# The values of four token tiles computed for all eight experts at once, in a GNN and attention kernel on one core

## The chip, the core and the metric

The kernel runs on one core of a Trainium2 chip. Its time is the device time of one execution in microseconds (us). The names of the engines are those of the profile: PE is TensorE (matmuls), PEld its loads of weights, DVE is VectorE, ACT is ScalarE, POOL is GpSimd, and SP is SyncE, which here only starts transfers. PEclk is the clock that PE was granted: 1.00 is 2.4 GHz and 0.50 is 1.2 GHz, and nothing lies between but means over a stretch.

## What is computed

A graph convolution over 1250 nodes of width 1024, then, after a layernorm, eight attention heads in which each token picks one of eight experts for its values and for its output. The part that the change touches:

```python
gates = sigmoid((x @ w_gate).reshape(b, n, HEADS, EXPERTS).transpose(0, 2, 1, 3))
sel = argmax(gates, axis=-1)
gm = one_hot(sel, EXPERTS) * gates
values = einsum('bhne,ehdk,bnd->bhnk', gm, value_experts, x)
sim = where(causal_mask, finfo.min, einsum('bhid,bhjd->bhij', q * SCALE, k))
out = einsum('bhij,bhjk->bhik', softmax(sim), values)
out = einsum('bhne,ehkd,bhnk->bhnd', gm, output_experts, out)   # summed over heads
```

## The kernel before

**Values.** The tokens are 10 tiles of 128. For one head, the values of all eight experts for a tile are a product of 128 tokens by 1024 by 512 columns (8 experts of 64). Each product of fp32 numbers is made of three matmuls over a high and a low part (`three`, L649 to L651). `values_tile(g, t)` is a turn: turns 0 to 4 take the tiles in pairs for the first four experts, turns 5 to 9 the same pairs for the last four. A turn is 2 tiles x 8 slices of 128 rows x 3 matmuls, 48 matmuls of 256 columns, into half a bank for each tile. `pick(g, t)` on DVE then multiplies the 512 columns by the one-hot choice of experts (L1956), and sums over four experts, into `v_raw` (L1962) in turns 0 to 4, and into `v_rest` (L1964) in turns 5 to 9, where a further addition (L1966) joins the two. Two banks alternate, so PE may be two turns ahead of `pick` at most.

**Weights.** A head's values have eight chunks of 128x512. Chunks 0 to 3 hold the first four experts, chunks 4 to 7 the last four. SP loads a chunk to one of four `raw` buffers. ACT copies it to `ring_hi` (`split_hi`, L546), and DVE subtracts that from it to `ring_lo` (`split_lo`, L561). The chunks of the output weights ("O") are split in the same order, by two instructions of 64 partitions on each engine (L543 and L544, L555 and L557). All of them pass through the same four `raw` buffers and 14 places of the ring, in one fixed order. `pe.wait_ge(chunk_lo, ...)` in `values_tile` holds PE until the chunk it needs has been split by DVE.

**Attention beside values.** While PE computes the values of head g+1 turn by turn, it also does the attention of head g between these matmuls: a row of `sim`, transposes of the probabilities (L1228) and products with the values (L1220, L1221). ACT and DVE do the softmax, one row of 128 tokens at a step. Their step i (`attention(g, beside)`, i from 0 to 10) belongs to PE's turn i-1. At the end of step i they split the chunks that the table `chunks_in_attention` names for i, every instruction in the order written. Step i on DVE also does `pick(g+1, i-2)`; at an even i, the transposed probabilities' low parts (`pT_lo`, L2008) stand around that pick: one ahead of it, the others behind. PE waits for the first two of them at its third and fourth step of the odd turns.

**Output.** After turn 9 PE computes the outputs of head g-1: 17 tiles of tokens sorted by expert (`y_tile`, L1499 and L1500) with the projections of the next head's queries and keys between them. It begins with `s_group`, transposes of the sorted rows (L1477), placed in turn 9 ahead of its last matmuls; ACT copies them (`s_hi`, L1124), DVE takes the low part (`s_lo`, L2069), and only then may the first `y_tile` start. During the output, ACT and DVE split the first chunks of the values of the head after next at the steps that `chunks_in_output` names.

There are 10 turns for head 0 alone, ten for head 1 beside the attention of head 0, and for each g from 1 to 6 ten turns beside attention g, followed by output g-1. The last attention and the last two outputs follow.

The lines of the two tables of splits before:

```python
return {0: ("V", g + 1, 4, 6), 1: ("V", g + 1, 6, 8), **queries, 4: ("O", g - 1, 0, 2), 5: ("O", g - 1, 2, 4),
        **{6 + i: ("O", g - 1, 4 + i, 5 + i) for i in range(4)}}
return {1 + i: ("V", h + 3, i, i + 1) for i in range(4)}      # chunks_in_output, h + 3 < HEADS
```

## Time and profile before

| | |
|---|---|
| median of three runs | 1476.03 us (1469.61 to 1477.78) |
| profiled execution, its own time | 1472.44 us |
| span of the profile | 1470.7 us |
| PE busy | 1283.2 us, 87% |
| DVE busy | 984.5 us, 67% |
| ACT busy | 628.6 us, 43% |
| mean granted clock of PE | 0.947 |

Matmuls are pipelined: one of 256 columns has a duration of 280 ns in the records, but the next starts well before it ends. So the cost of a matmul is read as the time from its start to the start of the next, and not from its duration.

### The profile page before, as it was taken

How to read it: one execution, taken by the hardware profiler on the slowest of the kernel's cores; microseconds unless marked ns; L12 is line 12 of the kernel's file. 1: busy time of each engine (PE TensorE's matmuls, PEld its weight loads, DVE VectorE, ACT ScalarE, POOL GpSimd, SP SyncE). 2: the span in 40 equal slices, each digit the busy share in tenths (PEclk: the TensorE clock that was granted, in tenths of full speed). 3: DMA queues.
4: the chain of work that ended last, by engine and by line, in shares of the span. 5: the costliest groups of instructions: out<-in, count | busy, mean ns of one | idle time of the engine just before them, and what ended most of it. 6: DMA issues, size and time to landing. Idle time of an engine off the chain costs nothing.

```text
span 1470.7 us, 24094 instructions
## 1 busy us (share of the span) xinstructions
PE 1283.2 (87%) x8179; PEld 1106.2 (75%) x8180; DVE 984.5 (67%) x1926; ACT 628.6 (43%) x1171; POOL 439.6 (30%) x528
## 2 busy tenths in 40 slices
PE   5678897998899999999999999999999999956744
PEld 4446575787699998987997998898899799834632
DVE  7676887877456665775875676686587667555633
ACT  4667686312311233444434444444443434344432
POOL 4355574000000002006205403601620640363336
PEclk9899999999999999999999999999999999976767
DMA  7000101131704002219417514721831851375428
GB/s 238 1 1 17 42 2 44 72 115 66 262 2 119 15 1 73 85 27 164 121 30 130 144 40 92 140 81 37 150 119 30 143 133 37 69 162 95 68 77 140
DMA packets 127279, 124.43 MB, mean 85 GB/s; under 512 B 99479, under 2 KB 99479, under 8 KB 125111
## 3 DMA queue, kind: packets, MB, share of 16 engines
q0 software_dynamic: 22144, 46.32, 17.9%
q1 hardware_dynamic: 105015, 76.56, 17.8%
q8 instruction: 70, 1.15, 0.3%
q14 instruction: 50, 0.41, 0.1%
HBM read 62.43 MB, written 90.69 MB: 104 GB/s over the span
## 4 chain that ended last, share of the span: by engine, by line
PE 61%; DVE 12%; issue 4%; DMA 2%; ACT 2%; POOL 1%; POOLq 0%; SPq 0%; DVEq 0%; ACTq 0%
PE bank L649 12%; PE bank L651 12%; PE bank L650 12%; PE bank L1346 5%; PE bank L1499 4%; PE bank L1500 4%; DVE rowstat L1983 2%; PE bank L1220 2%; PE bank L1443 2%; PE bank L1444 2%; DVE pT_lo L2008 2%; PE bank L1221 1%; PE bank L1228 1%; DVE picked L1956 1%; PE bank L1460 1%
## 5 line engine op out<-in xcount | busy, mean ns | idle before, releaser
L649 PE MATMUL bank<-ring_hi,xT_hi 128*128 128x256 f32 (+1 forms) x1440 | 452.4, 314 | 6.1 <-DVE y_own L2076 4.0
L651 PE MATMUL bank<-ring_hi,xT_lo 128*128 128x256 f32 (+1 forms) x1440 | 429.2, 298 | 0.0
L650 PE MATMUL bank<-ring_lo,xT_hi 128*128 128x256 f32 (+1 forms) x1440 | 428.5, 298 | 0.0
L649 PEld LDWEIGHTS bank<-ring_hi,xT_hi 128*128 128x128 f32 x1440 | 279.0, 194 | 17.9 <-issue 9.0
L651 PEld LDWEIGHTS bank<-ring_hi,xT_lo 128*128 128x128 f32 x1440 | 277.9, 193 | 7.4
L650 PEld LDWEIGHTS bank<-ring_lo,xT_hi 128*128 128x128 f32 x1440 | 279.0, 194 | 3.5
L868 POOL DMA_INDIRECT out_dram<-y_prob,tok x36 | 56.2, 1562 | 382.7 <-ACT y_prob L1131 372.4
L1040 ACT ACTIVATE pT_hi<-bank 128x512 fp32r<-128x512 f32 x120 | 71.6, 598 | 192.7 <-PE bank L1228 192.7
L1031 ACT ACTIVATE prob<-bank,rowstat 128x256 f32<-128x256 f32 (+4 forms) x80 | 72.1, 901 | 141.8 <-DVE rowstat L1987 138.1
L1983 DVE TENSOR_REDUCE rowstat<-bank 128x1 f32<-128x256 f32 (+4 forms) x80 | 76.3, 954 | 74.1 <-PE bank L1447 73.2
L2008 DVE TENSOR_TENSOR pT_lo<-bank,pT_hi 128x512 fp32r<-128x512 f32 x120 | 80.4, 686 | 40.9 <-ACT pT_hi L1040 40.4
L1707 DVE TENSOR_SCALAR onehot<-iota,now,key_offset 128x320 bf16<-128x320 f16 x320 | 98.5, 371 | 8.1 <-issue 5.7
L868 POOL DMA_INDIRECT out_dram<-y_own,tok x54 | 85.7, 1587 | 26.9 <-issue 13.7
L1220 PE MATMUL bank<-pT_hi,vv 128*128 128x256 f32 x240 | 70.2, 312 | 23.2 <-DVE pT_lo L2008 22.7
L844 POOL DMA_INDIRECT o_dram<-o_rows,row_at x80 | 81.5, 1019 | 24.5 <-issue 20.4
L801 POOL TENSOR_SCALAR dyn<-iota,pool_src 128x128 bf16<-128x128 f16 x92 | 59.4, 656 | 89.3 <-PE bank L1287 87.5
L1265 PE MATMUL bank<-onehot 128*128 128x320 bf16 x320 | 63.2, 309 | 25.4 <-DVE onehot L1707 12.0
L561 DVE TENSOR_TENSOR ring_lo<-raw,ring_hi 128x512 fp32r<-128x512 f32 x89 | 58.7, 689 | 37.5 <-ACT ring_hi L546 37.5
L649 PE MATMUL bank<-xT_hi,ring_hi 128*128 128x512 f32 (+3 forms) x216 | 78.7, 364 | 4.6 <-DVE ring_lo L561 4.0
L546 ACT ACTIVATE ring_hi<-raw 128x512 fp32r<-128x512 f32 x97 | 57.4, 626 | 55.7 <-DMA raw<-L_ffn_value_experts_dram 54.6
L1228 PE MATMUL bank<-ident,prob 128*128 128x128 f32 x480 | 75.5, 283 | 3.1 <-DVE prob L2002 3.1
L650 PE MATMUL bank<-xT_lo,ring_hi 128*128 128x512 f32 (+3 forms) x216 | 77.4, 358 | 0.0
(237 smaller groups left out, 2648.4 us busy)
## 6 DMA issues: line engine op xcount, KB each, us to landing
raw<-L_ffn_value_experts_dram SPq DMA_DIRECT2D x128, 128.0 KB
raw<-_ffn_output_experts_dram SPq DMA_DIRECT2D x128, 128.0 KB
o_dram<-o_sorted SPq DMA_DIRECT2D x8, 1096.5 KB, 7.2
o_sorted<-o_dram SPq DMA_DIRECT2D x8, 1096.5 KB, 5.3
h<-in_x_dram SPq DMA_DIRECT2D x9, 512.0 KB, 5.7
xres<-in_x_dram SPq DMA_DIRECT2D x9, 512.0 KB, 3.3
out_dram<-xres SPq DMA_DIRECT2D x9, 512.0 KB, 2.6
raw<-in_L_gnn_W_dram SPq DMA_DIRECT2D x16, 256.0 KB
```

The source lines that it names most:

```text
L649: return [pe.matmul(acc_ap, w_hi, m_hi_ap, start=start, stop=False), pe.matmul(acc_ap, w_hi, m_lo_ap, start=False, stop=False), pe.matmul( ...
L650: pe.matmul(acc_ap, w_hi, m_lo_ap, start=False, stop=False),
L651: pe.matmul(acc_ap, w_lo, m_hi_ap, start=False, stop=stop)]
L844: pool.indirect_dma_start(o_dram[h][:, :], bass.IndirectOffsetOnAxis(ap=row_at[:, t, h:h + 1], axis=0), rows_of(h)[:, t, :], None).then_in ...
L868: pool.indirect_dma_start(out[:, :], bass.IndirectOffsetOnAxis(ap=tok[:, h % 2, j:j + 1], axis=0), y_tile_of(h, j)[:, :], None, bounds_che ...
L1031: act.activation(prob[:, i % 2, 0:w], bank[:, 2:5, :].rearrange("p b c -> p (b c)")[:, 0:w], ACT.Exp, bias=rowstat[:, 0, i % 2:i % 2 + 1], ...
L1220: pe.matmul(o, vv[:, u, :], pT_hi[:, nj % 2, cols(jj, 2 * P)], start=u == 0, stop=False)
L1228: last = pe.transpose(bank[:, 5 + n % 2, (2 * jj + i) * P:(2 * jj + i + 1) * P], prob[:, i, cols(2 * k + jj)], ident[:, :])
L1346: last = pe.matmul(bank[:, 2 * (t % 2) + n, :], a[:, t % 2, u, :], of[:, u, cols(n, HALF)], start=(begin and u == 0), stop=(end and u == T ...
L1707: return dve.tensor_scalar(to, iota[:, :], of, key_offset[:, b:b + 1], ALU.subtract, ALU.is_equal)
L1983: dve.tensor_reduce(rowstat[:, 2, i % 2:i % 2 + 1], bank[:, 2:5, :].rearrange("p b c -> p (b c)")[:, 0:w], AX_X, ALU.max).then_inc(max_don ...
L2008: dve.tensor_tensor(pT_lo[:, n % 2, :], bank[:, 5 + n % 2, :], pT_hi[:, n % 2, :], ALU.subtract).then_inc(pT_lo_done, 1)
```

## The change

Six turns stay as they were in shape, four become whole tiles. `TURNS` lists for each turn the half (0 or 1, or 2 for whole) and the tiles. Tiles 2, 3, 4 and 5 each get a turn of 8 x 3 matmuls of 512 columns, of which 256 are read from one place of the ring and 256 from another; the pairs (0, 1), (6, 7) and (8, 9) go twice over 256 columns as before. Both halves of the weights are thus needed from turn 1 on, and the first four chunks are released in turn 7. `pick` sums over eight experts in a whole turn (64 columns for one tile). The addition of `v_rest` is left in turns 1, 8 and 9. Which four experts lie in which half changes with the head, so that the two places lie in the order of the experts.

```diff
+TURNS = [(0, (0, 1)), (1, (0, 1)), (2, (2,)), (2, (3,)), (2, (4,)), (2, (5,)), (0, (6, 7)), (0, (8, 9)), (1, (6, 7)),
+         (1, (8, 9))]
+def experts_from(h, half):
+    return HALF_EXPERTS * (half if h % 3 != 2 and h else 1 - half)
...
-            return {0: ("V", g + 1, 4, 6), 1: ("V", g + 1, 6, 8), **queries, 4: ("O", g - 1, 0, 2), 5: ("O", g - 1, 2, 4),
-                    **{6 + i: ("O", g - 1, 4 + i, 5 + i) for i in range(4)}}
+            return {0: ("V", g + 1, 4, 8), **queries, 4: ("O", g - 1, 0, 2), 5: ("O", g - 1, 2, 4),
+                    9: ("O", g - 1, 4, 6), 10: ("O", g - 1, 6, 8)}
...
-                return {1 + i: ("V", h + 3, i, i + 1) for i in range(4)}
+                return {4 + i: ("V", h + 3, i, i + 1) for i in range(4)}
...
-                half = t // 5
-                for side in range(2):
-                    tile = 2 * (t % 5) + side
+                half, tiles = TURNS[t]
+                for side, tile in enumerate(tiles):
                     for k in range(KT):
                         chunk = 4 * half + k // 2
-                        if attend and k % 2 == 0:
-                            attend(4 * side + k // 2)
-                        if t % 5 == 0 and side == 0 and k % 2 == 0:
+                        if attend and (half == 2 or k % 2 == 0):
+                            attend(k if half == 2 else 4 * side + k // 2)
+                        if t < 2 and side == 0 and k % 2 == 0:
                             pe.wait_ge(chunk_lo, chunk_number("V", g, chunk) + 1)
...
+                        if half == 2:
+                            low, high = sorted(slots_of("V", g)[4 * n + k // 2] for n in range(2))
+                            of = [w[:, low:high + 1:high - low, cols(k % 2, 2 * P)] for w in (ring_hi, ring_lo)]
+                            to = bank[:, t % 2, :].rearrange("p (n c) -> p n c", n=2)
...
-                if half == 0:
+                if half != 1:
                     dve.tensor_reduce(v_raw[:, two, :], of, AX_X, ALU.add).then_inc(value_done, 1)
```

Three places show how instructions move; the lines of the changed kernel are 9 to 16 higher for the same code. First, ACT at the last step of an attention, step 10, up to the start of the output. `prob` is the softmax of step 9, `oT` the copy at the end of step 10, 64x512 rows are output weights. Before:

```order
L1031 ACTIVATE prob,rowstat<-bank,rowstat 128x1280
L543 ACTIVATE ring_hi<-raw 64x512
L544 ACTIVATE ring_lo<-raw 64x512
L1040 ACTIVATE pT_hi<-bank 128x512 x5
L1050 ACTIVATE oT<-bank 128x256
L1124 ACTIVATE s_hi<-bank 128x512
```

And in the changed kernel, from the same softmax on:

```order
L1040 ACTIVATE prob,rowstat<-bank,rowstat 128x1280
L552 ACTIVATE ring_hi<-raw 64x512
L553 ACTIVATE ring_lo<-raw 64x512
L552 ACTIVATE ring_hi<-raw 64x512
L553 ACTIVATE ring_lo<-raw 64x512
L1049 ACTIVATE pT_hi<-bank 128x512 x5
L1059 ACTIVATE oT<-bank 128x256
L552 ACTIVATE ring_hi<-raw 64x512
L553 ACTIVATE ring_lo<-raw 64x512
L552 ACTIVATE ring_hi<-raw 64x512
L553 ACTIVATE ring_lo<-raw 64x512
L1133 ACTIVATE s_hi<-bank 128x512
```

Step 9 splits two chunks where it split one, and four instructions now stand between `oT` and `s_hi`, where none stood. Second, DVE at the same place. Before, from the scaling of `prob` of step 9:

```order
L2002 TENSOR_SCALAR prob<-prob,rowstat 128x1280
L555 TENSOR_TENSOR ring_hi<-raw,ring_hi 64x512
L557 TENSOR_TENSOR ring_lo<-raw,ring_lo 64x512
L2008 TENSOR_TENSOR pT_lo<-bank,pT_hi 128x512
L1956 TENSOR_TENSOR picked<-bank,top 128x512
L1964 TENSOR_REDUCE v_rest<-picked 128x128
L1966 TENSOR_TENSOR v_raw<-v_raw,v_rest 128x128
L2008 TENSOR_TENSOR pT_lo<-bank,pT_hi 128x512 x4
L2069 TENSOR_TENSOR s_lo<-bank,s_hi 128x512
```

And in the changed kernel, from the second of the chunks of step 9 on:

```order
L564 TENSOR_TENSOR ring_hi<-raw,ring_hi 64x512
L566 TENSOR_TENSOR ring_lo<-raw,ring_lo 64x512
L2024 TENSOR_TENSOR pT_lo<-bank,pT_hi 128x512
L1970 TENSOR_TENSOR picked<-bank,top 128x512
L1978 TENSOR_REDUCE v_rest<-picked 128x128
L1982 TENSOR_TENSOR v_raw<-v_raw,v_rest 128x128
L2024 TENSOR_TENSOR pT_lo<-bank,pT_hi 128x512 x4
L564 TENSOR_TENSOR ring_hi<-raw,ring_hi 64x512
L566 TENSOR_TENSOR ring_lo<-raw,ring_lo 64x512
L564 TENSOR_TENSOR ring_hi<-raw,ring_hi 64x512
L566 TENSOR_TENSOR ring_lo<-raw,ring_lo 64x512
L2085 TENSOR_TENSOR s_lo<-bank,s_hi 128x512
```

Four splits stand ahead of `s_lo` here too, and the first `pT_lo` has four splits ahead of it instead of two. Third, ACT at the start of an attention, steps 0 and 1, where 128x512 rows are chunks of the next head's values. Before:

```order
L1031 ACTIVATE prob,rowstat<-bank,rowstat 128x256
L1110 ACTIVATE o_rows_147<-bank 128x10x128
L546 ACTIVATE ring_hi<-raw 128x512 x2
L1031 ACTIVATE prob,rowstat<-bank,rowstat 128x256
L546 ACTIVATE ring_hi<-raw 128x512 x2
```

And in the changed kernel:

```order
L1040 ACTIVATE prob,rowstat<-bank,rowstat 128x256
L1119 ACTIVATE o_rows_147<-bank 128x10x128
L555 ACTIVATE ring_hi<-raw 128x512 x4
L1040 ACTIVATE prob,rowstat<-bank,rowstat 128x256
L1049 ACTIVATE pT_hi<-bank 128x512
```

All four chunks are split ahead of the second softmax row, and PE asks for the first of them at the start of turn 1 instead of turn 5.

## Rows read from the trace of the kernel before

**Rows 1.** The page: span, and each engine's busy time, share and instructions.

```profile
span 1470.7 us, 24094 instructions
...
PE 1283.2 (87%) x8179; PEld 1106.2 (75%) x8180; DVE 984.5 (67%) x1926; ACT 628.6 (43%) x1171; POOL 439.6 (30%) x528
```

**Rows 2.** Busy time by stretch: two periods of a head, and two short stretches.

```profile
core 0: us, PE busy (x) PEld busy (x) DVE busy (x) ACT busy (x) POOL busy (x), PEclk, DMA share, GB/s
689.70:811.10 121.40, 116.06 (x823) 105.99 (x823) 84.87 (x145) 52.57 (x92) 37.84 (x30) 1.00 0.45 96
...
1053.80:1176.70 122.90, 117.50 (x823) 107.49 (x824) 84.89 (x145) 52.37 (x92) 37.46 (x30) 0.99 0.45 96
...
470.70:473.90 3.20, 3.20 (x17) 3.20 (x16) 1.05 (x5) 0.56 (x2) 0.00 (x0) 0.50 0.04 9
1054.40:1057.80 3.40, 3.40 (x18) 3.40 (x18) 0.53 (x1) 0.00 (x0) 2.79 (x3) 0.52 0.99 158
```

**Rows 3.** PE in order of time, value matmuls; start, duration, line.

```profile
419.98 0.28 PE L649 MATMUL bank<-ring_hi,xT_hi 128*128 128x256 f32 x1
...
425.74 0.28 PE L649 MATMUL bank<-ring_hi,xT_hi 128*128 128x256 f32 x1
```

**Rows 4.** PE in order of time: first of six matmuls of 512 columns, and what follows.

```profile
380.17 0.39 PE L649 MATMUL bank<-xT_hi,ring_hi 128*64 128x512 f32 x1
...
381.54 0.28 PE L649 MATMUL bank<-xT_hi,ring_hi 128*64 128x256 f32 x1
```

**Rows 5.** DVE groups by shape: busy, mean ns.

```profile
L1962 DVE TENSOR_REDUCE v_raw<-picked 128x128 f32<-128x512 f32 x40 | 43.2, 1080 | 1.4
L1966 DVE TENSOR_TENSOR v_raw<-v_raw,v_rest 128x128 f32<-128x128 f32 x40 | 11.7, 292 | 1.4
L1983 DVE TENSOR_REDUCE rowstat<-bank 128x1 f32<-128x512 f32 x16 | 10.9, 684 | 3.0 <-PE bank L1447 3.0
```

**Rows 6.** PE's waits in time order in one period; [idle before, releaser].

```profile
838.94 0.39 PE L1220 MATMUL bank<-pT_hi,vv 128*128 128x256 f32 x1 [0.66 <-DVE pT_lo L2008]
...
873.21 0.39 PE L1220 MATMUL bank<-pT_hi,vv 128*128 128x256 f32 x1 [0.68 <-DVE pT_lo L2008]
...
890.43 0.39 PE L1220 MATMUL bank<-pT_hi,vv 128*128 128x256 f32 x1 [0.57 <-DVE pT_lo L2008]
...
898.42 0.49 PE L1499 MATMUL bank<-ring_hi,s_hi 128*128 x1 [0.94 <-DVE s_lo L2069]
```

**Rows 7.** ACT in order of time, steps 9 and 10.

```profile
883.27 0.62 ACT L543 ACTIVATE ring_hi<-raw 64x512 fp32r<-64x512 f32 x1
883.91 0.63 ACT L544 ACTIVATE ring_lo<-raw 64x512 fp32r<-64x512 f32 x1
...
895.65 0.39 ACT L1050 ACTIVATE oT<-bank 128x256 f32<-128x256 f32 x1 [1.78 <-PE bank L1221]
896.81 0.60 ACT L1124 ACTIVATE s_hi<-bank 128x512 fp32r<-128x512 f32 x1 [0.77 <-PE bank L1477]
```

**Rows 8.** DVE in order of time, steps 9 and 10.

```profile
885.93 0.69 DVE L557 TENSOR_TENSOR ring_lo<-raw,ring_lo 64x512 fp32r<-64x512 f32 x1
887.06 0.69 DVE L2008 TENSOR_TENSOR pT_lo<-bank,pT_hi 128x512 fp32r<-128x512 f32 x1 [0.44 <-ACT pT_hi L1040]
...
897.44 0.69 DVE L2069 TENSOR_TENSOR s_lo<-bank,s_hi 128x512 fp32r<-128x512 f32 x1 [2.84 <-ACT s_hi L1124]
```

**Rows 9.** PE at the start of turn 1, and DVE's splits there.

```profile
819.84 0.36 PE L649 MATMUL bank<-ring_hi,xT_hi 128*128 128x256 f32 x1
...
820.06 1.32 DVE L561 TENSOR_TENSOR ring_lo<-raw,ring_hi 128x512 fp32r<-128x512 f32 x2 [3.41 <-ACT ring_hi L546]
```

**Rows 10.** PE's waits ahead of the slow stretches; [idle before, releaser].

```profile
469.87 0.35 PE L1443 MATMUL bank<-kh_st,q_st 128*128 128x256 f32 x1 [1.85 <-ACT prob L1031]
...
1051.65 0.49 PE L1499 MATMUL bank<-ring_hi,s_hi 128*128 x1 [0.91 <-DVE y_own L2076]
...
1053.85 0.36 PE L649 MATMUL bank<-ring_hi,xT_hi 128*128 128x256 f32 x1 [1.01 <-DVE y_own L2076]
```

More of the change, by code:

```diff
@@ L508, in load_chunks @@
                     to = to.rearrange("p (n e c) -> p n e c", n=2, e=HALF_EXPERTS)
-                    first = HALF_EXPERTS * (k // 4)
+                    first = experts_from(h, k // 4)
                     for n in range(2):
@@ L1408, in values_tile @@
                     pe.wait_ge(y_dve, CAP * (g - 2) - 1)
-                half = t // 5
-                for side in range(2):
-                    tile = 2 * (t % 5) + side
+                half, tiles = TURNS[t]
+                for side, tile in enumerate(tiles):
                     for k in range(KT):
                         chunk = 4 * half + k // 2
-                        place = slots_of("V", g)[chunk]
-                        if attend and k % 2 == 0:
-                            attend(4 * side + k // 2)
-                        if t % 5 == 0 and side == 0 and k % 2 == 0:
+                        if attend and (half == 2 or k % 2 == 0):
+                            attend(k if half == 2 else 4 * side + k // 2)
+                        if t < 2 and side == 0 and k % 2 == 0:
                             pe.wait_ge(chunk_lo, chunk_number("V", g, chunk) + 1)
-                        last = three(pe, bank[:, t % 2, cols(side, 2 * P)], xT_hi[:, k, cols(tile)], xT_lo[:, k, cols(tile)],
-                                     ring_hi[:, place, cols(k % 2, 2 * P)], ring_lo[:, place, cols(k % 2, 2 * P)],
-                                     k == 0, k == KT - 1)[-1]
-                        if t % 5 == 4 and side == 1 and k % 2 == 1:
+                        if half == 2:
+                            low, high = sorted(slots_of("V", g)[4 * n + k // 2] for n in range(2))
+                            of = [w[:, low:high + 1:high - low, cols(k % 2, 2 * P)] for w in (ring_hi, ring_lo)]
+                            to = bank[:, t % 2, :].rearrange("p (n c) -> p n c", n=2)
+                        else:
+                            of = [w[:, slots_of("V", g)[chunk], cols(k % 2, 2 * P)] for w in (ring_hi, ring_lo)]
+                            to = bank[:, t % 2, cols(side, 2 * P)]
+                        last = three(pe, to, xT_hi[:, k, cols(tile)], xT_lo[:, k, cols(tile)], *of, k == 0, k == KT - 1)[-1]
+                        if t in (7, 9) and side == 1 and k % 2 == 1:
                             last.then_inc(chunk_used, 1)
-                if t % 5 < 4:
+                if t not in (7, 9):
                     last.then_inc(values_pe, 1)
@@ L1951, in pick @@
                     sums_sent(dve, g - 3, (5,))
-                half, two = t // 5, slice(2 * (t % 5), 2 * (t % 5) + 2)
-                first = g * EXPERTS + HALF_EXPERTS * half
-                hot = top[:, two, first:first + HALF_EXPERTS].unsqueeze(3).broadcast_to([P, 2, HALF_EXPERTS, DH])
-                mul = picked[:, t % 2, :].rearrange("p (t e c) -> p t e c", t=2, e=HALF_EXPERTS)
-                dve.tensor_tensor(mul, bank[:, t % 2, :].rearrange("p (t e c) -> p t e c", t=2, e=HALF_EXPERTS), hot,
+                half, tiles = TURNS[t]
+                two = slice(tiles[0], tiles[-1] + 1)
+                count = EXPERTS // len(tiles)
+                first = g * EXPERTS + (experts_from(g, half) if half < 2 else 0)
+                hot = top[:, two, first:first + count].unsqueeze(3).broadcast_to([P, len(tiles), count, DH])
+                mul = picked[:, t % 2, :].rearrange("p (t e c) -> p t e c", t=len(tiles), e=count)
+                dve.tensor_tensor(mul, bank[:, t % 2, :].rearrange("p (t e c) -> p t e c", t=len(tiles), e=count), hot,
                                   ALU.mult).then_inc(picked_done, 1)
@@ L1964, in pick @@
                     dve.tensor_reduce(v_rest[:, t % 2, :, :], of, AX_X, ALU.add).then_inc(rest_done, 1)
-                    dve.wait_ge(rest_done, 5 * g + t - 4)
+                    dve.wait_ge(rest_done, 3 * g + max(t - 6, 1))
+                    if t == 1:
+                        dve.wait_ge(value_done, n)
                     dve.tensor_tensor(v_raw[:, two, :], v_raw[:, two, :], v_rest[:, t % 2, :, :], ALU.add).then_inc(value_done, 1)
```

6 lines of the change are left out of this document (3 added, 3 removed).

## The prediction

> **What bounds the kernel now.** The page comes first: PE is busy for 87% of the span and DVE for 67% [rows 1]. That is a mean over stages, so the next view is the busy time by stretch. From 560 to 1290 us the program repeats itself with a period of 121.4 us, in which PE is busy 116.1 us and DVE 84.9 [rows 2]. One period is ten turns of values beside an attention, and one output. PE bounds it, and the other engines matter only where PE waits for them.
>
> PE in order of time then gives the price of its instructions. From one value matmul of 256 columns to the 48th after it, a whole turn, it takes 5.76 us, 0.120 us each, though each has a duration of 0.28 [rows 3]. Six of 512 columns take 1.37 us, 0.228 each [rows 4]. So 512 columns cost nearly twice 256 columns: the gain to be had from wider matmuls is the 0.012 us between 0.240 and 0.228.
>
> Last come PE's waits. Within a period they are short and always at the same places: 0.66, 0.68 and 0.57 us for the second `pT_lo` of turns 3, 7 and 9, and 0.94 us for `s_lo` ahead of the first tile of the output [rows 6]. At these places PE and the pair ACT and DVE arrive almost together. Whatever is added there to ACT or DVE goes straight into the span.
>
> **What the change gives.**
> - Four turns of a head have 24 matmuls of 512 columns in place of 48 of 256: 24 x (0.240 - 0.228) = 0.28 us per turn, 9.0 us for 32 turns [rows 3, 4]. The trace has no matmul that reads 512 columns in two pieces. From below, it may cost the 0.240 us of its two pieces, and the gain is nothing; I take 0.228, as each piece is still 256 columns in a row, the length of today's reads.
> - A part of it is given back at once. In turns 3 and 5 the second `pT_lo` is reached three steps into the turn, and PE waits there for a chain on DVE that starts with the turn. Three steps of three matmuls gain 0.1 us and then wait 0.1 us longer: 0.2 us in each of 7 attentions, 1.4 us in all.
> - The addition to `v_raw` (0.29 us, [rows 5]) is left out in two turns of ten, 5 and 6. The one in turn 6 is done between the first and second `pT_lo` of turn 7, on which PE waits for 0.68 us [rows 6]. It gives 0.3 us in 7 attentions, 2.1 us.
> - The sum over experts has 64 outputs of eight in place of 128 of four, from the same 512 numbers. The group has a mean of 1080 ns, and the other reduction of 512 columns 684 ns [rows 5]. The whole turns lie between, or at either. I take 1080, because the numbers added are still 64 columns apart, as in the first and not the second; the other end, 0.4 us in two picks per attention that PE waits for, is worth 5.6 us and goes into the range.
>
> Together these give 9.0 - 1.4 + 2.1 = 9.7 us.
>
> **What the moved splits take.** These are three places, in order of their size.
>
> *The end of step 10.* In the changed order ACT does four halves of output chunks between `oT` and `s_hi`, and DVE four ahead of `s_lo`. Now ACT starts `oT` at 895.65, is then idle until PE's transposes are done, and starts `s_hi` at 896.81; DVE starts `s_lo` at 897.44 and has been idle for 2.84 us [rows 7, 8]. Work put there would hide in this idle time if it could begin early, but it stands behind `oT`, which waits for PE's last product of the attention. The first half starts about 0.29 us after `oT` does (they overlap a little: 0.1 of the 0.39), at 895.94, and takes 0.62; one follows another at 0.64 (883.27 to 883.91, the second half of the same chunk) [rows 7]. ACT is through after 4 x 0.64 at 898.5, and `s_hi` ends at 899.1. DVE starts on the first half at 896.56. Its halves take 0.69 us and a gap of 0.025, 0.715 together: four end at 899.42. `s_lo` starts there instead of at 897.44, 1.97 us later. PE waits for it 0.94 us already [rows 6], so nothing covers it: 1.97 x 6 outputs = 11.8 us.
>
> *The end of step 9.* One chunk more stands ahead of the first `pT_lo` of turn 9: 2 x 0.715 = 1.43 us on DVE. Before it the last half ends at 886.62, `pT_lo` starts at 887.06, so 0.44 us of idle time take their part, and the addition that step 9 no longer has takes 0.33 (0.29 and its gap). What is left is 0.66. The next `pT_lo` moves by as much, and PE waits for that one today [rows 6, 8]: 0.65 x 6 = 3.9 us.
>
> *The start of turn 1.* Now PE starts the values of turn 1 at 819.84 without a wait. DVE's first low part of chunks 4 and 5 starts at 820.06, after ACT's `o_rows`, and takes 0.69 of the 1.32 for two [rows 9]. PE follows a result of DVE at 0.29 us (`s_lo` ends at 898.13, PE starts at 898.42, [rows 6, 8]), thus at 821.04: 1.2 us lost. The other three chunks follow at under 0.7 us, while PE takes six matmuls, 0.72 us, for each, so there is no second wait. In the period with g = 1, PE comes later, behind a slow stretch, and I count nothing; 1.2 x 5 = 6.0 us.
>
> The chunks moved from steps 1, 6, 7 and 8 leave DVE and ACT earlier there, where PE waits for neither, and I count nothing for it. In the output the four splits at tiles 1 to 4 move to tiles 4 to 7. DVE is idle for 36.5 of a period's 121.4 us [rows 2], and no wait of PE stands before the last two tiles. With that cover gone it would cost at most the four splits of 0.69, 2.8 us per output.
>
> **The clock.** PE's waits can cost more than their length. Behind a wait of 1.85 us [rows 10] the granted clock is 0.50 from 470.7 to 473.9. After the pair of 0.91 and 1.01 us at 1051 to 1054 it is 0.52 up to 1057.8, and the period that holds this pair is 122.90 us instead of 121.40 [rows 2, 10]. The period before, with the same two waits, stays at 1.00. A fall costs 1.5 us there. The new wait ahead of the output is 0.94 + 1.97 = 2.9 us in one piece, longer than the waits that had a fall behind them. I count one fall for each: 6 x 1.5 = 9.0 us. The 1.2 us at turn 1 are shorter than those, and I count none.
>
> **The sum.** 11.8 + 3.9 + 6.0 + 9.0 - 9.7 = +21.0 us. The profiled execution took 1472.4 us, which gives 1493.4. It lies 3.6 us under the median of the three runs; I add half of that, 1495 us, against 1476.0: slower by 1.3%.
>
> The Trainium skill, in "TensorE: Matmul & The Clock Gate", section "Back-to-back issue gap", has a rule for the gap of a lone matmul at full clock: columns over 2.4 GHz and 2.5 ns. By it 256 columns are 109 ns and 512 are 216, and a pair saves 2.5 ns instead of 12: an estimate by that page is 1.9 us for the 768 pairs, 7.1 less than 9.0, and the sum would be about 1502. The trace does not agree on the 256 columns (120 ns in place of 109).
>
> **Rivals.**
> - *The wide matmuls gain nothing.* A matmul that reads two places costs two of 256 columns, 0.240 us. For it: no row shows such a read. Against it: pieces of 256 columns in a row are what every value matmul reads now. The sum loses 9.0 and gets back the 1.4: 1495 + 7.6 = 1503 us. The rule of the page just named would give nearly this.
> - *The clock also falls at turn 1.* The wait of 1.2 us stands 2 us behind the 64-column products of `turn_rows`. For it: the pair of 0.91 and 1.01 was enough. Against it: no lone wait of 1 us is followed by a slow stretch. Five falls, 7.5 us: 1502 us.
> - *The clock doesn't fall at the output.* The wait of 2.9 us may lie so that it does nothing, as the same pair did in one period and not in the other. 1495 - 9 = 1486 us.
> - *The splits of step 10 stay off the path* (the faster side). If ACT and DVE do them before PE's last product, the place being the 1.78 us for which ACT is idle ahead of `oT` and the 2.84 us of DVE ahead of `s_lo`, the 11.8, the 9.0 and the 3.9 fall away. It decides from about 3.4 us of hiding in a period (21.0 over six), half of it the clock. What is left is 6.0 - 9.7 = -3.7: 1470 us, and 1465 with the short reduction. Against it: both engines work in written order, and `oT` is written ahead of the splits.
>
> **How the numbers follow.** The forecast has a chance of 0.50, the two at 1502 and 1503 us 0.18 together, the one at 1486 with its mixtures (some of six falls) 0.20, and the faster side 0.12. The range is from 1479 to 1507: down to no fall of the clock and the short reduction (1486 - 5.6 = 1480), up to both upper rivals in part. What a measurement can tell from no change is about 0.5%, 7.4 us. The faster side splits in two: 0.05 faster (under 1468.6), 0.07 within. Slower by more than 0.5% is 0.88.
>
> **What would show it.** In the changed kernel's profile: value matmuls of 512 columns at 0.228 us from start to start; a PE wait at turn 1 of about 1.2 us for `ring_lo`; 1.2 instead of 0.57 us at the second `pT_lo` of turn 9, or the two first ones together; 2.9 us ahead of the first output tile for `s_lo`; a granted clock near 0.5 behind it, six times, as from 1054.4 to 1057.8 [rows 2]; a period of about 125.5 us (121.4 + 1.97 + 0.65 + 1.2 + 1.5, less 1.2 of gains). The prediction is wrong if the wait ahead of the output stays near 1 us, or if the halves of step 10 are found ahead of `oT`.

## The result and the profile after

The changed kernel takes 1489.8 us (median of four runs, 1487.8 to 1492.9). The kernel before, run beside it, takes 1472.8 (four runs, 1469.1 to 1477.8). The ratio is 1.0117 with a 95% interval of 1.0088 to 1.0146: slower, by 17.0 us between the medians. The profiled execution took 1490.65 us, 18.2 more than the profiled one of before.

PE's own work is hardly changed: 1281.1 us busy in place of 1283.2, at a mean granted clock of 0.946 in place of 0.947. Span and engines from the page of the changed kernel:

```profile
span 1488.9 us, 22550 instructions
...
PE 1281.1 (86%) x7412; PEld 1065.6 (72%) x7412; DVE 979.2 (66%) x1910; ACT 629.8 (42%) x1171; POOL 440.8 (30%) x528
```

So the loss lies in when PE works. The busy time by stretch (columns as in [rows 2]) shows four periods. The last two rows are stretches behind PE's wait ahead of the output, one in the first of these periods and one in the second:

```profile
685.18:810.93 125.75, 117.29 (x728) 102.08 (x728) 84.28 (x143) 52.65 (x92) 37.68 (x30) 0.99 0.44 92
810.93:935.06 124.13, 115.67 (x728) 100.76 (x728) 84.24 (x143) 52.73 (x92) 37.72 (x30) 1.00 0.45 95
935.06:1063.13 128.07, 118.74 (x727) 102.85 (x728) 84.42 (x143) 52.95 (x92) 37.73 (x30) 0.97 0.44 92
1063.13:1193.90 130.77, 120.41 (x727) 104.84 (x728) 84.51 (x143) 52.96 (x92) 38.10 (x30) 0.96 0.44 92
...
776.40:779.60 3.20, 3.20 (x11) 2.72 (x10) 2.31 (x5) 1.39 (x3) 1.14 (x1) 0.50 0.08 17
901.00:904.20 3.20, 3.20 (x16) 2.66 (x17) 3.13 (x6) 1.69 (x3) 0.01 (x1) 1.00 0.38 86
```

The second period has a clock of 1.00 throughout, like the same period before, and can be compared with it instruction by instruction:

```profile
811.16:932.51 121.35, 115.98 (x823) 105.93 (x824) 84.90 (x145) 53.17 (x93) 37.48 (x30) 1.00 0.46 97
```

124.13 less 121.35 is 2.78 us that has nothing to do with the clock. The first period differs from the second by a stretch at half clock, at 776.4: 1.62 us. I call these slow stretches; the last two periods hold more of them. In PE's order of time, that undisturbed period reads (start, duration, line, [idle before, releaser]):

```profile
820.61 0.38 PE L658 MATMUL bank<-ring_hi,xT_hi 128*128 128x256 f32 x1 [0.75 <-DVE ring_lo L570]
...
828.81 0.48 PE L658 MATMUL bank<-ring_hi,xT_hi 128*128 128x512 f32 x1
...
834.37 0.39 PE L1455 MATMUL bank<-kh_st,q_st 128*128 128x512 f32 x1
...
839.51 0.38 PE L1229 MATMUL bank<-pT_hi,vv 128*128 128x256 f32 x1 [0.72 <-DVE pT_lo L2024]
...
872.87 0.39 PE L1229 MATMUL bank<-pT_hi,vv 128*128 128x256 f32 x1 [0.35 <-DVE pT_lo L2024]
...
888.27 0.36 PE L1229 MATMUL bank<-pT_hi,vv 128*128 128x256 f32 x1 [0.34 <-DVE pT_lo L2024]
...
890.80 0.39 PE L1229 MATMUL bank<-pT_hi,vv 128*128 128x256 f32 x1 [0.68 <-DVE pT_lo L2024]
...
900.95 0.49 PE L1511 MATMUL bank<-ring_hi,s_hi 128*128 x1 [3.10 <-DVE s_lo L2085]
```

The wait of 0.94 us of [rows 6] is now 3.10, that of 0.57 in turn 9 has become two of 0.34 and 0.68, and one of 0.75 is new at turn 1. The waits of turn 3 (0.66) and turn 7 (0.68) are 0.72 and 0.35; turn 5 waits 0.35 in both kernels, which [rows 6] leave out. Subtracting each place's time from the start of its own period gives how late the changed kernel is there:

| place | late by, us | step | forecast |
|---|---|---|---|
| start of turn 1's values | 1.00 | +1.00 | +1.2 |
| start of turn 6, after the four whole turns | 0.25 | -0.75 | -0.9 |
| start of turn 9 | -0.10 | -0.35 | -0.3 |
| `s_group` | 0.60 | +0.70 | +0.65 |
| first tile of the output | 2.76 | +2.16 | +1.97 |
| end of the period | 2.78 | +0.02 | 0 |

Over the five periods from 562 us on, the changed kernel loses 1.1, 4.3, 2.8, 6.7 and 7.9 us, and 1.0 more from there to the end, the sixth period included: 23.9. It comes to 562 us 5.7 earlier than the kernel before, and 18.2 is what is left.

### The profile page after: what moved, and what is told of

Its sections match the earlier page's. It is cut to its first block, busy times and chain, and to the rows that moved or that the text cites. A ratio compares the mean times of both kernels' runs of the same rounds, so it can differ in the third digit from the quotient of the medians.

```text
span 1488.9 us, 22550 instructions
## 1 busy us (share of the span) xinstructions
PE 1281.1 (86%) x7412; PEld 1065.6 (72%) x7412; DVE 979.2 (66%) x1910; ACT 629.8 (42%) x1171; POOL 440.8 (30%) x528
## 3 DMA queue, kind: packets, MB, share of 16 engines
q1 hardware_dynamic: 105015, 76.56, 17.4%
## 4 chain that ended last, share of the span: by engine, by line
PE 49%; DVE 18%; issue 6%; DMA 6%; ACT 2%; POOL 1%; SPq 0%; POOLq 0%; DVEq 0%; ACTq 0%
PE bank L658 9%; PE bank L659 9%; PE bank L660 9%; PE bank L1355 5%; DMA raw<-L_ffn_value_experts_dram 4%; PE bank L1511 4%; DVE rowstat L1999 3%; PE bank L1512 3%; PE bank L1229 2%; DVE picked L1970 2%; DVE pT_lo L2024 2%; DVE ring_hi L564 2%; PE bank L1455 2%; PE bank L1456 1%; PE bank L1230 1%
## 5 line engine op out<-in xcount | busy, mean ns | idle before, releaser
L658 PE MATMUL bank<-ring_hi,xT_hi 128*128 128x256 f32 (+1 forms) x1184 | 406.8, 344 | 13.1 <-DVE ring_lo L570 7.0
L660 PE MATMUL bank<-ring_hi,xT_lo 128*128 128x256 f32 (+1 forms) x1184 | 383.3, 324 | 0.0
L659 PE MATMUL bank<-ring_lo,xT_hi 128*128 128x256 f32 (+1 forms) x1184 | 383.0, 324 | 0.0
L658 PEld LDWEIGHTS bank<-ring_hi,xT_hi 128*128 128x128 f32 x1184 | 228.1, 193 | 33.4 <-issue 8.8
L660 PEld LDWEIGHTS bank<-ring_hi,xT_lo 128*128 128x128 f32 x1184 | 227.0, 192 | 17.3
L659 PEld LDWEIGHTS bank<-ring_lo,xT_hi 128*128 128x128 f32 x1184 | 227.9, 193 | 10.8
```

The costliest lines, as they stand in the source:

```text
L658: return [pe.matmul(acc_ap, w_hi, m_hi_ap, start=start, stop=False), pe.matmul(acc_ap, w_hi, m_lo_ap, start=False, stop=False), pe.matmul( ...
L659: pe.matmul(acc_ap, w_hi, m_lo_ap, start=False, stop=False),
L660: pe.matmul(acc_ap, w_lo, m_hi_ap, start=False, stop=stop)]
```

## The experiments

All edits are to the changed kernel unless another is named. Those on one chip share runs of the kernel before, and each ratio is to that kernel. Its medians are 1472.8, 1469.5, 1472.4 and 1469.1 us in the four groups of runs: the result, the first four experiments, the next three, the last two. The changed kernel was run in the first group alone. So a few us between kernels of different groups say little, and such differences are read from the traces, place by place.

**The splits of steps 9 and 10 earlier.** If they cost what the terms say, moving them away brings back the waits of before.

```diff
-                    9: ("O", g - 1, 4, 6), 10: ("O", g - 1, 6, 8)}
+                    8: ("O", g - 1, 4, 6), 9: ("O", g - 1, 6, 7)}
...
-                return {4 + i: ("V", h + 3, i, i + 1) for i in range(4)}
+                return {1: ("O", h, 7, 8), **{4 + i: ("V", h + 3, i, i + 1) for i in range(4)}}
```

> The changed kernel with the output chunks 4 to 7 split at step 8 (two), step 9 (one) and tile 1 of the output (one), in place of two at step 9 and two at step 10. Theory (the four splits between oT and s_hi cost 2.2 us, a chunk more at step 9 costs 0.7 us in turn 9, and the wait of 3.1 us brings a fall of the clock of 1.5 us): the wait ahead of the first output tile is 0.9 to 1.0 us again in all six periods, no slow stretch stands behind it, the period is about 121.3 us, and the kernel takes 1490 - 6 x 2.9 - 9 = 1463 us. Rival A (the slow stretches come from the 512 column turns or from elsewhere, not from this wait): 1490 - 17 = 1473 us with slow stretches still there. Rival B (the work only moves: the halves at step 8 delay the softmax of row 9, or the one at tile 1 delays the first output tiles): over 1478 us, with a new wait in turn 9 or at tiles 1 to 3.

Measured: 1470.4 us, before 1469.5, ratio 0.9994 (0.9976 to 1.0012). The whole loss is gone, though the turns are the changed ones. The waits ahead of the outputs are 0.93 to 0.96 us in all six, none with a slow stretch behind. PE in order of time, and two stretches:

```profile
892.84 0.49 PE L1511 MATMUL bank<-ring_hi,s_hi 128*128 x1 [0.94 <-DVE s_lo L2085]
...
1065.70 0.39 PE L658 MATMUL bank<-ring_hi,xT_hi 128*128 128x256 f32 x1 [2.12 <-DVE ring_lo L570]
```

```profile
681.75:803.72 121.97, 115.86 (x728) 100.69 (x728) 84.20 (x143) 52.75 (x92) 38.22 (x30) 1.00 0.44 94
770.00:773.40 3.40, 3.40 (x19) 2.78 (x18) 3.33 (x6) 2.67 (x5) 0.55 (x1) 1.00 0.00 0
```

It missed the expected 1463 by 7 us. Slow stretches appear at 804, 927 and 1050 us, behind the pair of waits of 0.9 and 1.0 us that ends an output (the pair of [rows 10]), and one at 1067, behind the 2.12 us shown: four of about 1.5. The expectation had left the two that the changed kernel has behind such waits, at 1063 and 1080, so two more than expected make 3 us of the 7. ACT also waits eight times for a value chunk that has not landed, 6.4 us in all, as it does twice (4.1 us) in the changed kernel. The rest was not followed up. So the moved splits were the loss, but a fall of the clock taken away at one place can turn up at the next.

**The splits of turn 1 ahead of `o_rows`.** ACT's four `split_hi` of step 0 are placed ahead of its copy `o_rows`.

```diff
-                    if i == 0 and g:
-                        rows_part(g - 1, 5)
                     if i in beside:
                         split_hi(...)
+                    if i == 0 and g:
+                        rows_part(g - 1, 5)
```

> The changed kernel with ACT's four splits of value chunks at step 0 written ahead of its copy of the rows (o_rows) instead of behind it. Theory (PE waits at turn 1 because the splits stand behind o_rows, which waits for PE's turn_rows, while ACT is idle for 2.4 us before it): the wait of 0.75 us at turn 1 is gone in five periods, with the late start of the first matmul 1.0 us each: 1490 - 5 = 1485 us. Rival (the loads of these chunks land too late, as in two periods of the changed kernel, where one chunk cost 0.7 and 1.8 us more): ACT then waits ahead of o_rows, PE's first transposes of turn 1 come later, and the time stays at 1488 to 1492 us.

Measured: 1484.6 us, ratio 1.0110 (1.0072 to 1.0148). The median is the expected one, but it shows no gain: the ratio of the changed kernel, 1.0117, lies inside this interval. The trace does show it. The wait of turn 1 is gone in four periods of five; the fifth has 1.20 us, behind a chunk that landed late. In a period without a late chunk PE starts turn 2 16.3 us after the period's start, as in the kernel before, and in the changed kernel 17.4. The wait ahead of the output stays. Two rows of PE's order of time:

```profile
695.23 0.39 PE L658 MATMUL bank<-ring_hi,xT_hi 128*128 128x256 f32 x1 [1.20 <-DVE ring_lo L570]
...
773.74 0.50 PE L1511 MATMUL bank<-ring_hi,s_hi 128*128 x1 [3.10 <-DVE s_lo L2085]
```

**Only the two tables, with the turns of before.** The kernel before with the changed tables and nothing else. What it loses is the price of the moved splits where the turns are those of before.

```diff
-            return {0: ("V", g + 1, 4, 6), 1: ("V", g + 1, 6, 8), **queries, ...,
-                    **{6 + i: ("O", g - 1, 4 + i, 5 + i) for i in range(4)}}
+            return {0: ("V", g + 1, 4, 8), **queries, ..., 9: ("O", g - 1, 4, 6), 10: ("O", g - 1, 6, 8)}
...
-                return {1 + i: ("V", h + 3, i, i + 1) for i in range(4)}
+                return {4 + i: ("V", h + 3, i, i + 1) for i in range(4)}
```

> The kernel before, all turns as they were, with the places of the splits of the changed kernel alone (value chunks 4 to 7 at step 0, output chunks 4 to 7 at steps 9 and 10, value chunks at tiles 4 to 7 of the output). Theory (the loss comes from the places of the splits): turn 9 takes 1.0 us more, the wait ahead of the output is 3.0 us, with a fall of the clock of 1.5 us: 4.6 x 6 = 27 us over 1473, 1500 us, slower than the changed kernel, since the gains of the turns are missing. No wait at turn 1, which needs the first half alone. Rival (the loss comes from needing both halves of the weights at turn 1, or from the whole turns themselves): within 5 us of 1473.

Measured: 1510.7 us, ratio 1.0284 (1.0253 to 1.0316), some 10 us above what was expected, and 14 when it is counted from the kernel before beside it. PE's order of time has the waits of steps 9 and 10 at the forecast size, and one that was not foreseen:

```profile
777.92 0.36 PE L1220 MATMUL bank<-pT_hi,vv 128*128 128x256 f32 x1 [0.68 <-DVE pT_lo L2008]
780.46 0.39 PE L1220 MATMUL bank<-pT_hi,vv 128*128 128x256 f32 x1 [0.68 <-DVE pT_lo L2008]
790.61 0.79 PE L1499 MATMUL bank<-ring_hi,s_hi 128*128 x1 [3.10 <-DVE s_lo L2069]
...
840.35 0.50 PE L1443 MATMUL bank<-kh_st,q_st 128*128 128x512 f32 x1 [0.81 <-ACT prob L1031]
```

```profile
791.00:794.40 3.40, 3.40 (x11) 2.71 (x11) 2.19 (x4) 1.19 (x2) 0.10 (x1) 0.50 0.29 67
827.73:955.20 127.47, 118.01 (x824) 107.23 (x824) 85.03 (x145) 53.12 (x93) 37.77 (x30) 0.99 0.44 93
```

In five periods PE waits 0.81 us in turn 1 for a `prob` that stands behind all four `split_hi` on ACT: 4 us. The wait of 3.10 us has a slow stretch behind it in all six periods, four of them of double length (6.8 us): four times 1.5, 6 us. Together these are 10 us; the other 4 stay open. For the same reason the 21 us between this kernel and the changed one are not the gain of the turns alone. In the changed kernel there is no such wait behind the 0.75 us for which PE was held at that turn's start; that the one takes the place of the other is argued, not tested.

**The whole turns in narrow matmuls.** The whole tiles stay, each read as two pieces of 256 columns in 48 matmuls.

```diff
-                for side, tile in enumerate(tiles):
+                for side, tile in enumerate(tiles if half < 2 else 2 * tiles):
-                        if attend and (half == 2 or k % 2 == 0):
-                            attend(k if half == 2 else 4 * side + k // 2)
+                        if attend and k % 2 == 0:
+                            attend(4 * side + k // 2)
-                            low, high = sorted(slots_of("V", g)[4 * n + k // 2] for n in range(2))
-                            of = [w[:, low:high + 1:high - low, ...] ...]
+                            slot = sorted(slots_of("V", g)[4 * n + k // 2] for n in range(2))[side]
+                            of = [w[:, slot, ...] ...]
```

> The changed kernel with the four whole turns made of 48 matmuls of 256 columns again (first the one half of the experts for the tile, then the other), everything else as changed. Theory (a matmul of 512 columns costs 0.228 us and two of 256 0.240): 0.28 us more for each of 32 turns, less what PE waits for anyway: 1490 + 7.6 = 1497 us, and turn 2 takes 5.83 us between its rows of sim instead of 5.56. Rival (a pair saves only 2.5 ns at full clock, as the Trainium skill's rule for the gap in TensorE: Matmul & The Clock Gate has it): 1490 + 1.9 = 1492 us.

Measured: 1500.4 us, ratio 1.0208 (1.0190 to 1.0225): 10.6 above the changed kernel by the medians. A turn of 48 narrow matmuls lasts 5.82 us from its first to the row of `sim` behind it, where the 24 wide ones took 5.56 (828.81 to 834.37 above). PE in order of time:

```profile
839.96 0.36 PE L658 MATMUL bank<-ring_hi,xT_hi 128*128 128x256 f32 x1
...
845.78 0.40 PE L1455 MATMUL bank<-kh_st,q_st 128*128 128x512 f32 x1
```

So the first rival, that wide matmuls gain nothing, falls. The turn gives 0.26 to 0.27 us, 8.5 in 32 turns. Against the kernel before, this kernel is 1.10 us late behind turn 1 and still 1.10 at the start of turn 6, where the changed kernel is 0.25 late: the four turns alone make the difference, 0.85 us in an attention, close to the theory. What the times show beyond it is mostly the clock: before 695 us the profiled execution of this kernel has four slow stretches more, by their length, than that of the changed one (two around 76 us, one at 472, one at 660), 6.5 us.

**Both moves together.** If the two prices are independent, so are the two repairs.

> Both edits of the first two runs on the changed kernel: output chunks 4 to 7 split at step 8 (two), step 9 (one) and tile 1 of the output (one), and ACT's value splits at step 0 ahead of o_rows. Theory (the two waits are separate and add up): the median of 1470 of the first edit less 1.0 us in five periods, 1465 us, with 0.94 us ahead of the output and no wait for ring_lo at turn 1 where the chunks have landed. Rival (late loads of the value chunks, which cost one to three waits in the first edit's profile, now hold ACT ahead of o_rows): 1469 us or more, with PE waiting for ring_lo or for o_rows at turn 1.

Measured: 1465.1 us, before 1472.4, ratio 0.9950 (0.9933 to 0.9967). This is faster than the kernel before by 0.5%. One period, in which ACT waited 3.35 us for a late chunk, and ACT's waits for value chunks from 600 to 1300 us (total, count, longest):

```profile
804.61:925.45 120.84, 115.64 (x727) 100.67 (x728) 84.55 (x143) 52.65 (x92) 38.53 (x30) 1.00 0.46 98
```

```profile
ACT ring_hi L555 <- DMA raw<-L_ffn_value_experts_dram: 17.5, 6, 4.9
```

None of this profile's periods from 682 us on is free of both late chunks and slow stretches. The next kernel, which differs only in when the output splits its value chunks, has one:

```profile
1049.42:1169.77 120.35, 115.12 (x727) 100.56 (x728) 84.08 (x143) 52.62 (x92) 37.36 (x30) 1.00 0.47 97
```

That is 1.00 us less than the 121.35 of before, and it can be placed. PE is ahead of the kernel before by 0.26 us behind turn 2, 0.45, 0.74 and 0.85 behind turns 3, 4 and 5, by 1.20 after the `pT_lo` of turn 7, and by 1.00 at the end. So it is the changed turns and the addition left out that win here, once the splits are out of PE's way.

**The late chunks, from two sides.** A value chunk can be loaded only when a `raw` buffer is free, so chunks 4 to 7 land a time after the last split of the output. Two kernels split chunks 0 to 3 earlier. The first is the kernel with both moves, with these at tiles 2 to 5; the second is the changed kernel with them at tiles 1 to 4, as before the change.

```diff
-                return {1: ("O", h, 7, 8), **{4 + i: ("V", h + 3, i, i + 1) for i in range(4)}}
+                return {1: ("O", h, 7, 8), **{2 + i: ("V", h + 3, i, i + 1) for i in range(4)}}
```

> As the run with both edits, and the value splits in the output at tiles 2 to 5 in place of 4 to 7, so that the loads of the value chunks 4 to 7, which wait for these splits, start some 5 us earlier. Theory (these loads land late because they start late, among the scatters of the output that fill the DMA engines): no wait of ACT for a value chunk at step 0 in any of the periods, 2 to 3 us less than the run with both edits, 1463 us. Rival (they land late because the DMA engines are full whenever they start): the same time as the run with both edits and as many late chunks.

```diff
-                return {4 + i: ("V", h + 3, i, i + 1) for i in range(4)}
+                return {1 + i: ("V", h + 3, i, i + 1) for i in range(4)}
```

> The changed kernel with the value splits in the output at tiles 1 to 4, as in the kernel before, and nothing else. Theory (late value chunks at turn 1 of two periods cost 0.7 and 1.8 us and one fall of the clock of 1.5 us, because their loads start late): these go, 1490 - 4 = 1486 us; the waits of 0.75 us at turn 1 and 3.1 us ahead of the output stay. Rival (chunks 2 and 3 are loaded only after the splits at step 10, and have not landed at tiles 3 and 4, so that ACT and DVE stand still in the output and PE waits there for its tiles): 1490 us or more, with a wait of PE for y tiles behind tile 2.

Measured: 1464.3 us for the first, ratio 0.9954 (0.9937 to 0.9970), the same as the kernel with both moves. Its chunks still came late, so the theory of this run missed and its rival's signs came; that full DMA engines are the cause is not shown by them. ACT's waits there:

```profile
ACT ring_hi L555 <- DMA raw<-L_ffn_value_experts_dram: 13.8, 5, 5.4
```

And 1489.0 us for the second, ratio 1.0112 (1.0085 to 1.0138), where 1486 was expected. It has no late chunk at all in these periods, and still takes the time of the changed kernel. But its four runs range from 1484.6 to 1490.4, and the traces of the two kernels say more than the medians. Four periods, of this kernel and of the changed one:

```profile
688.18:1192.32 504.14, 470.33 (x2908) 409.14 (x2909) 337.14 (x569) 211.23 (x368) 150.15 (x117) 0.98 0.45 93
```

```profile
685.18:1193.90 508.72, 472.12 (x2908) 410.54 (x2909) 337.46 (x569) 211.28 (x368) 151.23 (x117) 0.98 0.44 93
```

This kernel is 4.6 us shorter here, one slow stretch less included, as its theory had it (4). It was 3.0 us behind already at 562 us, before the first split that was moved. So late chunks do cost PE what it waits for them, and it is the medians that are too coarse for it. Why they come late isn't found: the kernel before has none in its profile either, but the two tables alone have none with their splits at tiles 4 to 7.

**All tiles from 2 on whole.** Eight whole turns in place of four, with the last four output chunks split in the output and every value chunk released at the end of turn 9.

```diff
-TURNS = [(0, (0, 1)), (1, (0, 1)), (2, (2,)), ..., (2, (5,)), (0, (6, 7)), (0, (8, 9)), (1, (6, 7)), (1, (8, 9))]
+TURNS = [(0, (0, 1)), (1, (0, 1))] + [(2, (t,)) for t in range(2, TILES)]
```

> From the run with both edits: tiles 2 to 9 all whole (eight turns of 24 matmuls of 512 columns), tiles 0 and 1 in two halves in turns 0 and 1. All eight value chunks are released at the end of turn 9, so the output chunks 4 to 7 are split at tiles 0 to 3 of the output. Theory (each turn made whole gives 0.28 us, turns 7 and 9 give 0.1 us of it back, and an addition less between the pT_lo of turn 9 gives 0.3 us): 1465 - 9 + 1.4 - 2 = 1455 us, value matmuls of 512 columns at 0.23 us. Rival (the chain of the four raw buffers: output chunks split later hold back the loads of the value chunks, which then land late at tiles 4 to 7 and at turn 1): 1465 us or more, with waits of ACT for value chunks above 20 us in the periods.

Measured: 1489.0 us, ratio 1.0134 (1.0108 to 1.0160): the rival of this run was right. An undisturbed period lasts 119.06 us, 1.3 less than the 120.35 above, but few are undisturbed: the chunks, released all at once after turn 9, land late. A period, then waits of ACT and of PE (total, count, longest):

```profile
687.58:806.64 119.06, 114.24 (x632) 94.90 (x632) 83.03 (x141) 52.37 (x91) 37.48 (x30) 1.00 0.43 93
```

```profile
ACT ring_hi L554 <- DMA raw<-L_ffn_value_experts_dram: 47.4, 15, 12.7
...
PE bank L1512 <- ACT y_own L1141: 13.4, 2, 9.4
...
PE bank L659 <- DVE ring_lo L569: 11.2, 4, 3.6
```

**Steps 8 and 9.** The changed kernel with the four chunks one step earlier each, so that step 9 still splits two, and step 10 none. It parts the price of step 10 and its clock from that of turn 9.

```diff
-                    9: ("O", g - 1, 4, 6), 10: ("O", g - 1, 6, 8)}
+                    8: ("O", g - 1, 4, 6), 9: ("O", g - 1, 6, 8)}
```

> The changed kernel with the four output chunks at steps 8 and 9, two each, in place of steps 9 and 10: step 9 has as much to split as in the changed kernel, step 10 nothing, and the output has no output chunk. Theory (step 9 costs 0.7 us in turn 9 for itself, step 10 2.2 us and the fall of the clock): the two waits of pT_lo in turn 9 stay (0.3 and 0.7 us), the wait ahead of the output is 0.94 us without a slow stretch behind it: 1490 - 6 x 2.2 - 9 = 1468 us. Rival (both losses come from step 10's splits, or the two chunks at step 8 delay the softmax of row 9 into turn 9): 1463 us, or over 1472 us with a wait for prob at the start of turn 9.

Measured: 1474.8 us, ratio 1.0037 (1.0017 to 1.0058). It is 15.0 us faster than the changed kernel, and 4.4 slower than the first experiment, which splits one chunk less at step 9 (0.7 in six periods is 4.2). PE in order of time, and a period:

```profile
764.82 0.39 PE L1229 MATMUL bank<-pT_hi,vv 128*128 128x256 f32 x1 [0.68 <-DVE pT_lo L2024]
...
772.81 0.49 PE L1511 MATMUL bank<-ring_hi,s_hi 128*128 x1 [0.94 <-DVE s_lo L2085]
```

```profile
684.63:806.90 122.27, 115.70 (x727) 100.76 (x728) 84.18 (x143) 52.78 (x92) 37.70 (x30) 1.00 0.45 95
```

No slow stretch follows that 0.94. The expected 1468 was missed by 7 us, as much as in the first experiment. Late chunks account for some 3 of them: two periods last 2.8 us longer each, their slow stretch taken off, with waits of PE of 1.02 and 0.47 us in one and 2.50 in the other, where the changed kernel lost about 2.5 us to such waits.

## Why the prediction was right, and where its sizes were off

The forecast was 1495 us, slower, in a range from 1479 to 1507; 1489.8 was measured, 5 less. The mechanism was the one predicted. Its sum of +21.0 stands against +17.0 in the medians and +18.2 in the profiles. With the sizes measured below the same terms add up to about +23: 13.0 for step 10, 4.2 for step 9, 5.7 for turn 1 and 9.7 for the clock behind the outputs, less 9.3 for the turns and the additions. That the measured time lies as near as it does is in part luck, with slow stretches that no term held, some in each kernel. By its own terms:

- *The end of step 10: size off, 2.16 instead of 1.97.* The order was as written: `oT`, then the four halves, then `s_hi`. But the first half began 0.41 us after `oT`, not 0.29. 0.12 us is what ACT began late; every later step carried it along, and DVE added 0.07. ACT and DVE in order of time:

```profile
896.02 0.38 ACT L1059 ACTIVATE oT<-bank 128x256 f32<-128x256 f32 x1 [1.78 <-PE bank L1230]
896.43 0.63 ACT L552 ACTIVATE ring_hi<-raw 64x512 fp32r<-64x512 f32 x1
...
899.04 0.60 ACT L1133 ACTIVATE s_hi<-bank 128x512 fp32r<-128x512 f32 x1
```

```profile
897.09 0.69 DVE L564 TENSOR_TENSOR ring_hi<-raw,ring_hi 64x512 fp32r<-64x512 f32 x1 [2.12 <-ACT ring_hi L552]
...
899.96 0.69 DVE L2085 TENSOR_TENSOR s_lo<-bank,s_hi 128x512 fp32r<-128x512 f32 x1
```

- *The end of step 9: 0.70 instead of 0.66.* The row of DVE ahead of turn 9's first `pT_lo` is the forecast one, its last half at 886.71 and `pT_lo` right behind:

```profile
886.71 0.69 DVE L566 TENSOR_TENSOR ring_lo<-raw,ring_lo 64x512 fp32r<-64x512 f32 x1
887.43 0.69 DVE L2024 TENSOR_TENSOR pT_lo<-bank,pT_hi 128x512 fp32r<-128x512 f32 x1
```

- *The start of turn 1: size off, 1.00 instead of 1.2.* DVE's four low parts follow one another from 819.84 on; the row shows the first. The first ends at 820.55, and PE starts at 820.61, some 0.05 us behind it and not 0.29: the 0.29 was read from a matmul that waits for `s_lo`, another kind. The second experiment bears the price out in its trace, with 1.1 us a period. Nothing had been counted at g = 1, where a wait of 0.72 us stands at 569.

```profile
819.84 0.71 DVE L570 TENSOR_TENSOR ring_lo<-raw,ring_hi 128x512 fp32r<-128x512 f32 x1 [3.41 <-ACT ring_hi L555]
```

- *The gain of wide matmuls: right in size.* 0.27 us in a turn against 0.28. The pieces being apart costs nothing that the trace shows. 0.16 us were given back in turn 5 and 0.13 in turn 3, together 0.29 in place of the forecast 0.2: PE's lateness at the starts of turns 2 to 6 is 1.07, 0.80, 0.65, 0.36 and 0.25. By the Trainium skill, "TensorE: Matmul & The Clock Gate", section "Back-to-back issue gap", fewer and longer matmuls save 2.5 ns each, 0.06 us in a turn, an estimate by that page; the trace, with 0.27, does not agree.
- *The addition left out: right.* Turn 7's wait went from 0.68 to 0.35, -0.32 us in place of -0.3.
- *The sum over eight experts: the end taken was right.* The groups of DVE by shape have 1073 ns for the 64 outputs, beside 1070 for the reduction that is unchanged in form; it is not the 684 of [rows 5]. The last section says what sets it.

```profile
L1976 DVE TENSOR_REDUCE v_raw<-picked 128x64 f32<-128x512 f32 x32 | 34.3, 1073 | 1.1
...
L1978 DVE TENSOR_REDUCE v_rest<-picked 128x128 f32<-128x512 f32 x24 | 25.7, 1070 | 0.8
```

- *The splits moved in the output: right.* 34.11 us from the first tile to the period's end, 34.09 before.
- *The clock: the cause right, the count off.* Six falls were forecast and five came, one of them of double length; at 1.62 us each (six lengths, 9.7) they cost about the 9.0 that was counted. Behind the wait of 3.10 us at 900.95 there was none, as the second stretch of the profile after shows. But slow stretches came elsewhere too, which no term held. From 600 to 1295 us there are seven (eight by their length) where the kernel before has two. One stands behind a value chunk that landed late, for which ACT waited 2.60 us and then PE 1.83, with a clock of 0.50 from 1080.0 on:

```profile
1077.05 0.63 ACT L555 ACTIVATE ring_hi<-raw 128x512 fp32r<-128x512 f32 x1 [2.60 <-DMA raw<-L_ffn_value_experts_dram]
```

```profile
1078.46 0.39 PE L658 MATMUL bank<-ring_hi,xT_hi 128*128 128x256 f32 x1 [1.83 <-DVE ring_lo L570]
```

- *What pulled the other way and was not in the sum.* The two slow stretches of the kernel before near 470.7 and 570 us did not occur in the profiled execution of the changed one, which reached 562 us 5.7 us early; 1.8 of it were there before the first changed turn. That is why +23.9 us in the periods became +18.2, below the forecast +21.0, though the periods lost more than was counted. As far as these traces show this was luck and no effect of the change: the waits ahead of those stretches, of 1.85 and 2.39 us, stand unchanged in the changed kernel, and its clock stays at 1.00 behind them.

```profile
466.90 0.35 PE L1455 MATMUL bank<-kh_st,q_st 128*128 128x256 f32 x1 [1.85 <-ACT prob L1040]
...
562.41 0.36 PE L1455 MATMUL bank<-kh_st,q_st 128*128 128x256 f32 x1 [2.39 <-issue]
```

The rival in which the splits of step 10 stay off the path was refuted by the 3.10 us, and the rival of a fall at turn 1 by the clock of 1.00 in the whole of the period shown, with its 0.75 us there. One slip of the working changes nothing: 21.0 over six periods is 3.5 us and not 3.4. Open are two points. Why the clock falls behind one of two equal waits and not behind the other isn't settled. Nor is what makes single value chunks late.

## What to carry to other kernels

When work is moved, look at what it lands ahead of: the idle 2.84 us of DVE before `s_lo` looked like room, but work written behind `oT` could not start in it before `oT`'s own releaser came, and a forecast gain of 9.7 us became a loss of 17. Write such splits ahead of the instruction that waits for PE, as in the kernel with both moves, which keeps most of the gain and beats the kernel before by 0.5%. And give a wait of PE of 3 us a fall of the clock behind it, 1.5 to 1.6 us here, but give shorter waits only a chance of one, and expect the number of falls, and not their price, to miss: taken away at one place, some came back at another. Where a few such falls are as large as the effect, compare periods at a clock of 1.00, place by place, before the medians.

## What the runs showed of the hardware

- A matmul whose 512 moving columns come from two separate pieces of 256 takes 0.23 us from start to start, as one whose columns stand in a row ([rows 4]); two of 256 columns take 0.24.
- DVE's sum over 512 elements that stand 64 apart takes 1073 ns with eight summands for each of 64 outputs, and 1070 to 1083 with four for each of 128. The 684 to 686 ns of [rows 5] are a maximum along the row from a bank, with one output. A sum in the kernel before takes 80 outputs of eight elements in a row from SBUF, 640 in all, and fits them: 822 ns, between 684 for 512 elements and 956 for 768. So the distance between the elements sets the time, and not the number of outputs. Read beside this, the Trainium skill, "SBUF — State Buffer", section "Door 1: The DMA port swizzle (why `[64,N]` ≈ `[32,N]`)", says that an access which crosses to another line of 16 bytes pays for it; this trace agrees in direction. The sum over elements in a row, in the kernel before:

```profile
L1910 DVE TENSOR_REDUCE pos_f<-at_pos 128x80 f32<-128x640 f32 x1 | 0.8, 822 | 0.0
```

- PE follows the end of a DVE result by some 0.05 us at turn 1 and by 0.3 at the output's first tile, two kinds of matmul in one kernel: a follow-on time is read from the same kind.
- A fall of the granted clock to 0.50 is no certain thing behind one and the same wait. Five kernels have the wait of 3.10 us (3.12 at the first output) ahead of all six outputs: the changed one, the one with the splits ahead of `o_rows`, the two tables alone, the narrow whole turns, and the splits at tiles 1 to 4. A slow stretch stands at 26 of these 30 waits. All eleven profiled kernels have the wait of 2.39 us near 565, and a slow stretch stands behind it in four; ten have the wait of 1.85 us near 469, and three a slow stretch behind it.
- A value chunk, a transfer that mostly lands before it is wanted, made ACT wait 12.7 us at the longest in the kernel with eight whole turns and 5.4 where it was split at tiles 2 to 5. A slack that is read from the median of a transfer isn't its slack in every period.
